# ScalarE's order around the first pair's distances: operands, one column rounding and both exponentials ahead of three gate roundings

## The chip, the cores and the metric

The kernel runs on the 8 cores of one Trainium2 chip. Each core handles 4 of the 32 graphs by itself, and no core talks to another. The metric is the device time in microseconds (us) of the slowest core, taken as a median of runs.

## The reference

For each of 32 graphs with 256 nodes and 128 features it computes a layer norm with ReLU, a gated update, a second layer norm with ReLU and an attention over a given adjacency. The change touches the first half only:

```python
h = relu(layernorm(x))
c = relu(bn(conv1d(h, conv1_w)));  x_conv = relu(bn(conv1d(c, conv2_w, taps=17)) + h)
s = h @ w_se.T + b_se;             dist = |s_n|^2 + |s_m|^2 - 2 s_n.s_m
A = exp(-dist);                    x_nmp = A @ relu(h @ w_msg.T + b_msg)
r, z, n from  [x_conv, x_nmp] @ w_ih.T  and  h @ w_hh.T     # "gates", f32 in split form
x = x + (1 - z) * n + z * h        # then the attention layer on x
```

## The kernel before

A core's four graphs b = 0..3 form two pairs, k = 0 and 1. The whole program is unrolled: each engine (TensorE, VectorE, ScalarE, GpSimd, SyncE) has one list of operations in an order written by hand, and each operation waits on semaphores for its inputs. So an operation that waits holds up all that follows in its engine's list, even what would be ready.

Products in full precision are made of three fast ones: an operand v is rounded to a high part (`*_rounded`, a copy to the type f32r), VectorE subtracts it from v to give the low part (`*_rest`), and TensorE adds hi\*hi, hi\*lo and lo\*hi. `gate_rounded(part)` does so for a third of the gate weights `g_w`, 128x384 values, and `gate_rest(part)` follows on VectorE. `h_rounded(b)` and `h_rest(b)` do it for the state columns `hT[b]`.

The distances of pair k take this path: VectorE writes the sides `lr`, TensorE transposes them (`lrT_(k)`, L1122), ScalarE copies them from PSUM into `dl` and `dr` in four activations of 16x256 (`dist_operands(k)`, L495), TensorE multiplies them (`dist(b)`, L1131), ScalarE takes the exponential into `edge[b]` (`exp_dist(b)`, L502), VectorE multiplies with the adjacency (`edge_product(b)`, L274) and TensorE adds up the messages (`nmp(b)`, L1139).

Graph 2 is under way behind it: `hT_(2)` (L1099) transposes its normed rows into PSUM, ScalarE's `h_cols(act, 2)` (L224) moves them to `hT[2]`, and TensorE's `conv1(2)` (L1105) multiplies them; ScalarE then makes `c1_cols(2)` (L473).

TensorE's list in this stretch is: `lrT_(0)`, 16 more products of the long convolution (`conv2_*`, L1146), `dist(0)`, `dist(1)`, `hT_(2)`, 13 `conv2_*` products, `conv1(2)`, further `conv2_*`, `gate_z_h(0)` (L1086 to L1088, needs `h_rest(0)` and `gate_rest(0)`), `hT_(3)`, `nmp(0)`, `nmp(1)`, `messages(2)`, `messages(3)`, `gate_z_n(0)` (needs `n_lo_(0)` and `gate_rest(1)`).

VectorE's list is: `h_rest(1)`, `odd_rest(1)`, `edge_product(0)`, `h_rest(0)` (L283), `gate_rest(0)`, `xn1_(3)`, `gate_rest(2)`, `edge_product(1)`, `hb_sum(0)`, `h_rounded(2)`, `hb_sum(1)`, `conv2_cols(0)`, `conv2_cols(1)`, `gate_rest(1)`, `n_lo_(0)` (L772).

The gate weights come with one DMA of 576 KB; `gate_rounded` waits for all of it.

Of the kernel before, what the change touches and what calls it, by code (L numbers as in the profile page):

```python
# [64 lines left out]
def build(nc, x0, x1_in, x23, adj, adj_t, front, bias, w_a, att_in, w_taps0, w_taps1, w_taps2, w_taps3, w_gates, out):  # L65
# [6 lines left out]
    with ctx:  # L72
# [78 lines left out]
        def ps_cols(n):  # L151
            return bank[:, n, 0:N]
# [4 lines left out]
        def ps_tiles(n):  # L157
            return bank[:, n, :].rearrange("p (t m) -> p t m", t=NT)
# [61 lines left out]
        def rounded(eng, out, in_):  # L220
            return eng.activation(out, in_, ACT.Copy) if eng is nc.scalar else eng.tensor_copy(out, in_)  # L221
# [5 lines left out]
        def h_cols(eng, b):  # L227
            eng.wait_ge(hT_mm, b + 1)
            positive(eng, hT[b][:, :], ps_cols(BANK_HT[b])).then_inc(hT_done[b], 1)
# [35 lines left out]
        def messages_out(eng, b):  # L265
            eng.wait_ge(msg_mm, b + 1)
            eng.wait_ge(emb_done, b + 1)
            positive(eng, msg[b][:, :, :], ps_tiles(BANK_MSG[b])[:, :, 0:D]).then_inc(msg_done[b], 1)
# [8 lines left out]
        def h_rounded(eng, b):  # L277
            eng.wait_ge(hT_done[b], 1)
            rounded(eng, h_hi[b][:, :], hT[b][:, :]).then_inc(h_split[b], 1)
# [60 lines left out]
        def gate_rounded(eng, part):  # L340
            eng.wait_ge(gate_loaded, 16)
            rounded(eng, g_wh[:, gate_parts[part], :], g_w[:, gate_parts[part], :]).then_inc(gate_split[part], 1)
# [125 lines left out]
        def _(act):  # L468
# [20 lines left out]
            def dist_operands(k):  # L489
                act.wait_ge(lrT_mm, k + 1)  # L490
                act.wait_ge(dist_padded, 1)
                for t in range(NT):
                    for a, side in enumerate((dl[k], dr[k])):
                        top = (NT * t + a) * Q
                        last = act.activation(  # L495
                            side[0:LR, :].rearrange("q (g t n) -> q g t n", g=G, t=NT)[:, :, t, :],
                            ps_cols(BANK_SIDES[k])[top:top + LR, :].rearrange("q (g n) -> q g n", g=G), ACT.Copy)
                last.then_inc(lrT_done, 1)

            def exp_dist(b):  # L500
                act.wait_ge(dist_mm, b + 1)
                act.activation(edge[b][:, :, :], ps_tiles(BANK_DIST[b]), ACT.Exp, scale=2.0).then_inc(ed_done, 1)  # L502
# [76 lines left out]
            sums_rounded(act, 3)  # L579
            odd_rounded(act, 1)  # L580
            messages_out(act, 0)
            gate_rounded(act, 2)
            h_rounded(act, 1)
            gate_rounded(act, 0)
            dist_operands(0)
            gate_rounded(act, 1)
            exp_dist(0)
            exp_dist(1)
            h_rounded(act, 0)
            h_cols(act, 2)  # L590
            c1_cols(2)
# [974 lines left out]
```

## Time and profile before

| | |
|---|---|
| time, median of 3 runs | 74.79 us (74.2 to 80.28) |
| the profiled execution | 73.74 us, spans of its cores 70.9 to 71.8 us |
| TensorE busy | 65.2 us of the span (91%) |
| VectorE busy | 58.8 us (82%) |
| ScalarE busy | 45.8 us (64%) |
| GpSimd busy | 15.5 us (22%) |
| chain that ended last | TensorE 59%, DMA 15%, ScalarE 9%, VectorE 4% |

A span runs from the first to the last instruction of a core; the time holds some 1.9 us more than the longest span. The chain is followed back from the last instruction, at each step to what released it. Busy shares are means over stages; what counts below is the order of single operations between 15 and 26 us.

### The profile page before, as it was taken

The numbers are of one execution on the slowest core, as the hardware profiler recorded it, in microseconds if no ns is written. First come the engines' busy times: TensorE is split into PE (matmuls) and PEld (weight loads), VectorE is DVE, ScalarE is ACT, GpSimd is POOL, SyncE is SP. The second block draws the span as 40 slices with busy tenths as digits, with TensorE's granted clock in tenths as the row PEclk, the third lists the DMA queues.
The fourth block names the chain that finished last, engine by engine and source line by source line (L and its number), as shares of the span: only waits on it lengthen the run. The fifth ranks groups of instructions, "written<-read, shape, count | busy, mean of one in ns | idle before, by whom it ended". The sixth has DMA issues, their size and how long they took to land.

```text
span 71.8 us, 1649 instructions; the slowest of 8 cores (70.9 to 71.8 us)
## 1 busy us (share of the span) xinstructions
PE 65.2 (91%) x466; PEld 60.8 (85%) x466; DVE 58.8 (82%) x221; ACT 45.8 (64%) x130; POOL 15.5 (22%) x56
## 2 busy tenths in 40 slices
PE   4998979998899999999999999999999999789800
PEld 4996869997899999999999999989999779687600
DVE  0089899999599996978995748988789999999970
ACT  0992599539953807499422540266959789999940
POOL 5878000409400000000005000600342343300000
PEclk9999999999999999999999999999999999999998
DMA  0988999998200000000000000000000000002122
GB/s 4 210 174 234 331 319 278 295 333 325 78 8 0 0 5 0 9 0 0 0 0 0 0 0 0 9 0 0 0 0 5 0 0 9 0 0 73 61 73 85
DMA packets 2788, 5.24 MB, mean 73 GB/s; under 512 B 315, under 2 KB 1500, under 8 KB 2780
## 3 DMA queue, kind: packets, MB, share of 16 engines
q1 hardware_dynamic: 2592, 4.99, 23.7%
q10 hardware_dynamic: 188, 0.15, 0.6%
q8 instruction: 4, 0.07, 0.3%
q14 instruction: 4, 0.03, 0.1%
HBM read 4.61 MB, written 0.52 MB: 72 GB/s over the span
## 4 chain that ended last, share of the span: by engine, by line
PE 59%; DMA 15%; ACT 9%; SPq 5%; DVE 4%; issue 3%; DVEq 1%
PE bank L1146 16%; DMA g_w<-w_gates_dram 15%; PE bank L1086 6%; PE bank L1087 6%; PE bank L1088 6%; PE bank L1139 5%; PE bank L1297 4%; ACT edge L550 3%; PE bank L1293 3%; PE bank L1131 2%; ACT xn L556 2%; PE bank L1115 1%; PE bank L1105 1%; ACT raw L221 1%; ACT dr L495 1%
## 5 line engine op out<-in xcount | busy, mean ns | idle before, releaser
L393 POOL TENSOR_TENSOR var<-mv,eps 128x2 f32<-128x2 f32 x4 | 1.0, 239 | 27.9 <-DVE mv L844 27.9
L1092 PE MATMUL bank<-bias_ones 128*128 128x128 f32 x24 | 5.4, 416 | 1.0 <-DVE bias_ones L905 1.0
L1092 PEld LDWEIGHTS bank<-bias_ones 128*128 128x128 f32 x24 | 5.1, 321 | 1.0 <-DVE bias_ones L905 1.0
L1146 PE MATMUL bank<-cv_hi,c_wl 128*128 128x256 f32 x34 | 5.4, 285 | 0.0
L1146 PE MATMUL bank<-cv_lo,c_wh 128*128 128x256 f32 x34 | 5.3, 286 | 0.0
L1318 PE MATMUL bank<-r_t,raw 128*128 128x128 f32 x32 | 4.9, 287 | 0.1
L1146 PE MATMUL bank<-cv_hi,c_wh 128*128 128x256 f32 x34 | 4.9, 283 | 0.0
L399 POOL TENSOR_TENSOR imag<-mag,half 128x2 f32<-128x2 f32 x4 | 2.8, 689 | 9.3 <-ACT adjT L540 9.3
L1318 PEld LDWEIGHTS bank<-r_t,raw 128*128 128x128 f32 x32 | 4.1, 191 | 0.6 <-ACT raw L221 0.6
L1146 PEld LDWEIGHTS bank<-cv_hi,c_wl 128*128 128x128 f32 x34 | 4.6, 189 | 0.0
L1146 PEld LDWEIGHTS bank<-cv_lo,c_wh 128*128 128x128 f32 x34 | 4.6, 189 | 0.0
L1146 PEld LDWEIGHTS bank<-cv_hi,c_wh 128*128 128x128 f32 x34 | 4.5, 189 | 0.0
L1297 PE MATMUL bank<-z_t 128*128 128x256 f32 x16 | 4.4, 389 | 0.0
L550 ACT ACTIVATE edge<-edge,rmin 128x256 f32<-128x256 f32 x8 | 4.0, 506 | 0.5 <-DVE rmin L877 0.5
L1139 PE MATMUL bank<-edge,msg 128*128 128x256 f32 x16 | 4.0, 384 | 0.0
L525 ACT ACTIVATE z_t<-bank,gate_b 128x256 f32<-128x256 f32 x4 | 1.9, 473 | 3.2 <-PE bank L1088 3.2
L677 DVE BATCH_NORM_STATS2 stat<-x_in 128x6 f32<-128x128 f32 x8 | 1.9, 280 | 2.5 <-DMA x_in<-x_dram 2.5
L1086 PE MATMUL bank<-n_hi,g_wh 128*128 128x256 f32 x12 | 3.9, 328 | 0.0
L1086 PE MATMUL bank<-h_hi,g_wh 128*128 128x256 f32 x12 | 3.9, 326 | 0.0
L1146 PE MATMUL bank<-cv_hi,c_sh 128*128 128x256 f32 x18 | 3.5, 292 | 0.5 <-issue 0.5
L1146 PE MATMUL bank<-cv_lo,c_sh 128*128 128x256 f32 x18 | 3.7, 299 | 0.0
L1146 PE MATMUL bank<-cv_hi,c_sl 128*128 128x256 f32 x18 | 3.7, 294 | 0.0
(182 smaller groups left out, 229.4 us busy)
## 6 DMA issues: line engine op xcount, KB each, us to landing
adjT<-adj_t_dram SPq DMA_DIRECT2D x2, 512.0 KB, 10.1
adj_in<-adj_dram SPq DMA_DIRECT2D x2, 512.0 KB, 13.0
raw<-w_taps_dram SPq DMA_DIRECT2D x3, 256.0 KB, 6.9
g_w<-w_gates_dram SPq DMA_DIRECT2D x1, 576.0 KB, 10.7
out_dram<-msg SPq DMA_DIRECT2D x4, 128.0 KB, 1.8
raw<-w_taps_dram SPq DMA_DIRECT2D x1, 320.0 KB, 5.9
x_in<-x_dram SPq DMA_DIRECT2D x1, 256.0 KB, 7.8
fronts<-front_dram SPq DMA_DIRECT2D x1, 137.0 KB, 3.7
```

Of the source, the lines that this page charges most:

```text
L399: pool.tensor_tensor(imag[b][:, :], mag2[b][:, :], half[:, 0, :], ALU.pow).then_inc(imag_done, 1)
L525: act.activation(z_t[b][:, :], ps_cols(BANK_ZI[b]), ACT.Tanh, scale=0.5, bias=gate_b[:, 1:2]).then_inc(z_t_done, 1)
L550: act.activation(att[b][:, t, :], att[b][:, t, :], ACT.Exp, scale=-1.0, bias=rmin[b][:, t:t + 1], accum_out=rsum[b][:, t:t + 1]).then_inc( ...
L1086: pe.matmul(out, w_hi, v_hi, start=start, stop=False, skip_group_check=shared)
L1087: pe.matmul(out, w_hi, v_lo, start=False, stop=False, skip_group_check=shared)
L1088: return pe.matmul(out, w_lo, v_hi, start=False, stop=stop, skip_group_check=shared)
L1092: pe.matmul(bank[:, n, 0:P], bias_ones[:, :].bitcast(fp32), bias_ones[:, :].bitcast(fp32), start=True, stop=True)
L1139: last = pe.matmul(ps_cols(BANK_NMP[b]), msg[b][:, m, :], edge[b][:, m, :], start=(m == 0), stop=(m == NT - 1))
L1146: last = pe.matmul(out, (w_lo if term == LH else w_hi)[:, m, :], (v_lo if term == HL else v_hi)[:, :, of], start=(start and n == 0), stop= ...
L1293: pe.matmul(ps_cols(BANK_XP[b]), a_w[:, :], h2T[b][:, :], start=True, stop=True).then_inc(xp_steps[b], 1)
L1297: pe.matmul(ps_cols(BANK_SCORE[NT * b + t]), xpT[b][:, t * P:(t + 1) * P], xpT[b][:, :], start=True, stop=True).then_inc(score_mm, 1)
L1318: last = pe.matmul(bank[:, BANK_PV[NT * b + t], 0:D], probT[b][:, m, t * P:(t + 1) * P], h2b[b][:, m, :], start=(m == 0), stop=(m == NT - 1))
```

## The change

Six calls in ScalarE's list change places; nothing is added or taken out, and no other engine's list changes. Before: gate 2, h_rounded(1), gate 0, dist_operands(0), gate 1, exponentials 0 and 1. After: dist_operands(0), h_rounded(1), exponentials 0 and 1, then gates 0, 2 and 1. The calls `h_rounded(act, 0)` and `h_cols(act, 2)` follow as before.

```diff
             messages_out(act, 0)
-            gate_rounded(act, 2)
+            dist_operands(0)
             h_rounded(act, 1)
-            gate_rounded(act, 0)
-            dist_operands(0)
-            gate_rounded(act, 1)
             exp_dist(0)
             exp_dist(1)
+            gate_rounded(act, 0)
+            gate_rounded(act, 2)
+            gate_rounded(act, 1)
             h_rounded(act, 0)
             h_cols(act, 2)
             c1_cols(2)
```

## Rows read from the trace of the kernel before

**Rows 1.** Cores: span and mean granted TensorE clock of three cores.
```profile
core 2: 71.6 us, clock 1.000
core 3: 71.8 us, clock 0.995
...
core 6: 71.1 us, clock 0.987
```
**Rows 2.** Page, the chain that ended last: shares of the span by engine.
```profile
PE 59%; DMA 15%; ACT 9%; SPq 5%; DVE 4%; issue 3%; DVEq 1%
```
**Rows 3.** Timeline, core 3, ScalarE: start and duration (us), line, tiles, idle and releaser.
```profile
15.49 0.52 ACT L221 ACTIVATE g_wh<-g_w 128x384 fp32r<-128x384 f32 x1 [1.85 <-DMA g_w<-w_gates_dram]
15.93 0.40 ACT L221 ACTIVATE h_hi<-hT 128x256 fp32r<-128x256 f32 x1
16.23 0.51 ACT L221 ACTIVATE g_wh<-g_w 128x384 fp32r<-128x384 f32 x1
16.64 0.36 ACT L495 ACTIVATE dl<-bank 16x256 fp32r<-16x256 f32 x1
...
17.79 0.38 ACT L495 ACTIVATE dr<-bank 16x256 fp32r<-16x256 f32 x1
...
18.76 1.09 ACT L502 ACTIVATE edge<-bank 128x512 f32<-128x512 f32 x2 [0.18 <-PE bank L1131]
...
20.03 0.39 ACT L224 ACTIVATE hT<-bank 128x256 f32<-128x256 f32 x1
```
**Rows 4.** Timeline, core 3, TensorE: transposed sides, distances, conv1(2).
```profile
15.44 0.38 PE L1122 MATMUL bank<-ident,lr 128*128 128x128 f32 x2
...
18.22 0.74 PE L1131 MATMUL bank<-dr,dl 128*128 128x256 f32 x4 [0.45 <-ACT dr L495]
...
20.58 0.60 PE L1105 MATMUL bank<-hT,fronts 128*128 128x256 f32 x2
```
**Rows 5.** Timeline, core 2, ScalarE: first operand copy, exponentials, h_rounded(0), h_cols(2).
```profile
16.43 0.37 ACT L495 ACTIVATE dl<-bank 16x256 fp32r<-16x256 f32 x1
...
18.62 1.09 ACT L502 ACTIVATE edge<-bank 128x512 f32<-128x512 f32 x2 [0.24 <-PE bank L1131]
19.59 0.42 ACT L221 ACTIVATE h_hi<-hT 128x256 fp32r<-128x256 f32 x1
19.89 0.39 ACT L224 ACTIVATE hT<-bank 128x256 f32<-128x256 f32 x1
```
**Rows 6.** Timeline, core 2, TensorE: transposed sides, distances, conv1(2), messages, first gate_n product.
```profile
16.01 0.38 PE L1122 MATMUL bank<-ident,lr 128*128 128x128 f32 x2
...
18.18 0.64 PE L1131 MATMUL bank<-dr,dl 128*128 128x256 f32 x4
...
20.44 0.59 PE L1105 MATMUL bank<-hT,fronts 128*128 128x256 f32 x2
...
22.17 1.97 PE L1139 MATMUL bank<-edge,msg 128*128 128x256 f32 x8
...
25.04 0.38 PE L1086 MATMUL bank<-n_hi,g_wh 128*128 128x256 f32 x1
```
**Rows 7.** Timeline, core 2, VectorE: h_rest(0), gate_rest(0), edge_product(1), n_lo_(0).
```profile
20.04 0.43 DVE L283 TENSOR_TENSOR h_lo<-hT,h_hi 128x256 fp32r<-128x256 f32 x1
20.38 0.55 DVE L346 TENSOR_TENSOR g_wl<-g_w,g_wh 128x384 fp32r<-128x384 f32 x1
...
21.83 0.69 DVE L274 TENSOR_TENSOR edge<-edge,adjT 128x512 f32<-128x512 f32 x1
...
24.55 0.42 DVE L772 TENSOR_TENSOR n_lo<-bank,n_hi 128x256 fp32r<-128x256 f32 x1
```
**Rows 8.** Timeline, core 6, TensorE: conv1(2).
```profile
19.87 0.60 PE L1105 MATMUL bank<-hT,fronts 128*128 128x256 f32 x2
```
**Rows 9.** Waits, core 2, TensorE: total us, times, longest us.
```profile
PE bank L1099 <- DVE xn L689: 1.5, 1, 1.5
```
**Rows 10.** Windows, core 2: stretch, length, busy by engine, granted clock, DMA, GB/s.
```profile
5.00:6.00 1.00, 0.20 (x2) 0.01 (x1) 0.73 (x6) 0.30 (x1) 0.91 (x3) 1.00 0.82 150
```

## Prediction

> **What bounds the kernel now.** I read the spans of the cores first, then the chain that ended last, then ScalarE, TensorE and VectorE side by side as timelines between 13 and 29 us, on several cores. The chain is TensorE's for 59% of the span [rows 2]: from the distances on, its list runs almost without a gap, so what delays it there comes out at the end. The cores confirm it. From the start of conv1(2) to the end of the span, core 2 takes 71.6 - 20.44 = 51.16 us, core 3 71.8 - 20.58 = 51.22 and core 6 71.1 - 19.87 = 51.23 [rows 1, 4, 6, 8]. So the span is the start of conv1(2) plus 51.2 us, whichever core, and the question is when conv1(2) starts.
>
> What starts it? On core 3 the gate weights land late: ScalarE idles 1.85 us for them and begins its first gate rounding at 15.49 [rows 3]. The transposed sides are in PSUM soon after 15.44, but the operand copies stand behind gate 2, the column rounding and gate 0 and start only at 16.64. TensorE idles 0.45 us before the distances at 18.22 [rows 3, 4]. That is the visible wait. On core 2 the weights are not late, the copies start 0.42 us after the transposes (16.01 to 16.43), and the distances at 18.18 follow TensorE's own work without idle time [rows 5, 6]. Both cores go on alike: conv1(2) starts 2.36 us behind the distances on core 3 and 2.26 on core 2.
>
> The second thing to see is how little room h_cols(2) has. conv1(2) reads its result. On core 3 h_cols(2) ends at 20.03 + 0.39 = 20.42, and conv1(2) starts at 20.58; on core 2 it ends at 20.28 and conv1(2) starts at 20.44 [rows 3 to 6]. With about 0.05 us from ScalarE's end to TensorE's start (17.79 + 0.38 = 18.17 to 18.22 [rows 3, 4]), the room is 0.16 - 0.05 = 0.11 us.
>
> **The change part by part.** The operand copies leave the wait for the gate weights. The price of a gate rounding in a row of activations is the step to the next start: 15.49 to 15.93 is 0.44, 16.23 to 16.64 is 0.41 [rows 3]; I take 0.43, so three are 1.29 us. Bounds: 3 x 0.41 = 1.23, and 3 x 0.52 = 1.56 if nothing overlaps.
>
> *Gain ahead.* The copies start 0.42 us behind the transposes wherever these are done, as on core 2. On core 3 that is 15.86 instead of 16.64. Core 2 has 18.18 - 16.01 = 2.17 us from transposes to distances [rows 6]; on core 3 that gives 15.44 + 2.17 = 17.61 instead of 18.22, a gain of 0.61. On core 2 the gain is nothing. The column rounding h_rounded(1) runs in the gap before the distances are made; its follower h_rest(1) on VectorE slips by under 0.2 us into time that VectorE has before edge_product(0), which waits for the exponential anyway. No DMA is issued in the moved calls, and the queues are not touched.
>
> *Loss behind.* The gates don't vanish: all three now lie between the exponentials and h_rounded(0), h_cols(2). Two of them stood in time in which nobody waited for ScalarE (before the sides were ready, on core 2), and the third under TensorE's distances. Core 2: the exponentials start at 18.62 as before, and the next activation at 19.59 [rows 5] is now gate 0. Then h_rounded(0) starts at 19.59 + 1.29 = 20.88, h_cols(2) 0.30 later at 21.18, it ends at 21.57, and conv1(2) starts at 21.62 instead of 20.44: +1.18 us. TensorE stands idle for these 1.2 us, for it reaches conv1(2) as before. Behind it wait the convolution's last products, gate_z_h(0), hT_(3), nmp(0), all of it.
>
> *VectorE.* h_rest(0) waits for h_rounded(0), which now ends at 20.88 + 0.42 = 21.30, so it starts at 21.33 instead of 20.04: +1.29. Behind it VectorE has no gap until n_lo_(0), which ends at 24.97 [rows 7] and would end at 26.26. gate_z_n(0) starts at 25.04 [rows 6], and would at 25.04 + 1.18 = 26.22 by TensorE's own list, but at 26.26 + 0.05 = 26.31 by n_lo_(0): another 0.09. Two other waits have room. gate_rest(0) ends at 20.93 + 1.29 = 22.22; gate_z_h(0) needs it, which with hT_(3) stands directly ahead of nmp(0), and nmp(0) moves from 22.17 to 23.35 [rows 6, 7]. edge_product(1) ends at 22.52 + 1.29 = 23.81, and nmp(1), the second half of the 1.97 us of messages, starts near 23.35 + 0.9 = 24.25. Nearly full TensorE work follows, so nothing gives time back; the low end of this edit is nothing, the high end 0.1 for a restart (the distances behind a stall took 0.74 us, without one 0.64 [rows 4, 6]).
>
> *Sum.* Core 2: +1.18 + 0.09 is 1.27, of which I take 1.25: span 71.6 + 1.25 = 72.85. Transposes to conv1(2) take 21.62 - 16.01 = 5.61 us in the new order. Core 3: 15.44 + 5.61 = 21.05 instead of 20.58, +0.47, span about 72.3. Core 6 stays below core 2 even at core 2's price: 71.1 + 1.25 = 72.35. The slowest is core 2 at 72.85, 1.05 above 71.8, so the profiled execution's 73.74 becomes 74.8. Its time is 1.05 below the median shown; the lower two of the three runs, 74.2 and 74.79, have their middle at 74.5, and I put 1.1 on that: 75.6 us, some 1.4% more.
>
> The page on ScalarE gives another size for the gates. The Trainium skill, "ScalarE: Activation LUTs", section "What ACT_TABLE_LOAD costs", has an ACTIVATE with immediate scale and bias at 186 ns plus 0.833 ns per element, and back-to-back ones overlapping by some 93 ns. By that page the estimate for a 128x384 rounding in a row is 0.413 us, three make 1.24, and the sum would be 0.05 lower; the trace's 0.52 and 0.51 for one [rows 3] agree with it, and the row's steps decide.
>
> **The rivals.**
> *A: faster, only the gain counts.* TensorE had idled for the operands on core 3, and this is gone; if h_cols(2) were still in time, core 3 would end 0.61 earlier, core 2 unchanged at 71.6, and the time would be about 0.2 lower, 73.5, or 74.3 on the scale of the runs. It decides if ScalarE's added work ahead of h_cols(2) is under the 0.11 us of room. For it: the idle 0.45 us. Against: 1.29 us against 0.11.
> *B: the loss is there but about half.* If in most executions the slowest core is one with late gate weights, as core 3 here, the added time is its +0.5: 75.0. For it: core 3 is the slowest of this execution. Against: core 2 is only 0.2 below it, loses 1.25 and then ends last.
> *C: slower by over 2%, through TensorE's clock.* The new idle stretch of 1.2 us could cost clock. Core 2 idled 1.5 us for its first normed rows, and the granted clock in that stretch is 1.00 [rows 9, 10], which is the 2.4 GHz level, so a stop as long as the new one cost nothing there, though early in the kernel. If it fell to the 1.2 GHz level, the products take twice as long: the work from conv1(2) to gate_z_n(0) is 25.04 - 20.44 = 4.6 us, and doubling a half of it to all of it adds 2.3 to 4.6, giving 78 to 80 us. The Trainium skill, "TensorE: Matmul & The Clock Gate", "What's actually happening", says that TensorE's clock is gated by its activity and that an idle engine falls from 2.4 to 1.2 GHz. By that rule case C is possible.
> *D: slower by over 2%, a wait behind the wait.* If gate_z_h(0), nmp(1) or the messages of graph 3 meet VectorE's lag of 1.29 with less room than I read, each adds a few tenths; 0.5 in all brings the loss to 1.6 us, 2.2%: 76.1 to 76.5. Against: the room of 0.4 us and more named above.
>
> **How the numbers follow.** Forecast 0.66, A 0.07, B 0.13, C 0.04, D 0.10. The likeliest gives 75.6; its own range is 75.0 to 76.2, from the bounds of the gates (-0.06, +0.27), the restart (0.1) and the place of the median. The whole range takes in B and D and leaves out C and most of A: 74.6 to 76.7. A measurement of this kernel can tell about 2%, or 1.5 us, from no change. C and D are above it and so is some of the forecast's upper side (0.04): slower 0.17. A and B are within it; faster by over 2% would need three times what TensorE idles here at the distances: 0.02. The rest, 0.81, is within 2%.
>
> **What would show it.** In the profile of the changed kernel: operand copies right behind the transposes on every core, by 0.42 us; the distances 2.17 us behind the transposes, with no idle ahead; gates in three steps of 0.43 behind the exponentials; TensorE idle about 1.2 us ahead of conv1(2) (L1105), released by ScalarE's hT; h_rest(0) late by about 1.3 on cores where the weights are early; conv1(2) 5.6 us behind the transposes and 51.2 to 51.4 us ahead of the end. The prediction is wrong if the stall at conv1(2) is under 0.8 us, if the 51.2 us grow by over 0.3, or if the granted clock falls behind the stall.

## The result: 1.0155 of the time before

The changed kernel takes 74.77 us (median of 20 runs, 74.47 to 75.95) against 73.75 us for the kernel before in as many runs: a ratio of 1.0155, 95% interval 1.0136 to 1.0174. It is slower, clearly, by about 1.1 us, and inside the 2% band. The profiled execution took 74.47 us with spans of 72.0 to 72.6 us; before they were 70.9 to 71.8. Ratios, their intervals and the mean spans below leave out the few executions that took over 1.5% longer than the shortest of their kernel, and medians do not; each run's ratio is taken to the kernel before as measured beside it (medians of 73.65 to 73.89 us).

The page of the changed kernel, slowest core (core 1), busy time and chain:

```profile
span 72.6 us, 1649 instructions; the slowest of 8 cores (72.0 to 72.6 us)
PE 64.5 (89%) x466; PEld 59.9 (83%) x466; DVE 58.6 (81%) x221; ACT 45.9 (63%) x130; POOL 17.9 (25%) x56
PE 64%; DVE 12%; DMA 9%; issue 5%; ACT 4%; SPq 2%; DVEq 1%
```

The work is the same, 1649 instructions, and TensorE is busy 0.7 us less than before in a span 0.8 longer: it waits, it does not work more. The chain is still TensorE's [rows 2]. ScalarE's timeline on that core, to be read against [rows 3, 5]; columns as there:

```profile
16.26 0.37 ACT L495 ACTIVATE dl<-bank 16x256 fp32r<-16x256 f32 x1 [2.15 <-PE bank L1122]
...
17.42 0.38 ACT L495 ACTIVATE dr<-bank 16x256 fp32r<-16x256 f32 x1
17.71 0.40 ACT L221 ACTIVATE h_hi<-hT 128x256 fp32r<-128x256 f32 x1
18.44 1.09 ACT L502 ACTIVATE edge<-bank 128x512 f32<-128x512 f32 x2 [0.33 <-PE bank L1131]
19.41 1.35 ACT L221 ACTIVATE g_wh<-g_w 128x384 fp32r<-128x384 f32 x3
20.65 0.41 ACT L221 ACTIVATE h_hi<-hT 128x256 fp32r<-128x256 f32 x1
20.96 0.38 ACT L224 ACTIVATE hT<-bank 128x256 f32<-128x256 f32 x1
22.13 0.57 ACT L473 ACTIVATE c<-bank,bn_b,bn_s 128x256 f32<-128x256 f32 x1 [0.79 <-PE bank L1105]
```

ScalarE now idles 2.15 us for the transposed sides, a stretch in which it had rounded two gates, and 0.33 us ahead of the exponentials. The three gates stand from 19.41 to the start of h_rounded(0) at 20.65, 1.24 us, and h_cols(2) behind them ends at 21.34. TensorE and VectorE on the same core, against [rows 6, 7]:

```profile
15.85 0.38 PE L1122 MATMUL bank<-ident,lr 128*128 128x128 f32 x2
...
18.00 0.64 PE L1131 MATMUL bank<-dr,dl 128*128 128x256 f32 x4
...
19.78 0.65 PE L1146 MATMUL bank<-cv_hi,c_wl 128*128 128x256 f32 x4
21.39 0.70 PE L1105 MATMUL bank<-hT,fronts 128*128 128x256 f32 x2 [0.97 <-ACT hT L224]
...
26.09 0.38 PE L1086 MATMUL bank<-n_hi,g_wh 128*128 128x256 f32 x1
```
```profile
19.29 0.70 DVE L274 TENSOR_TENSOR edge<-edge,adjT 128x512 f32<-128x512 f32 x1
21.10 0.43 DVE L283 TENSOR_TENSOR h_lo<-hT,h_hi 128x256 fp32r<-128x256 f32 x1 [1.11 <-ACT h_hi L221]
...
25.61 0.42 DVE L772 TENSOR_TENSOR n_lo<-bank,n_hi 128x256 fp32r<-128x256 f32 x1
```

Two new waits: TensorE 0.97 us for `hT` ahead of conv1(2), VectorE 1.11 us for `h_hi` ahead of h_rest(0). The distances at 18.00 follow TensorE's own work without idle time. Windows of core 1, columns as in [rows 10], show where the idle time lies and that the granted clock is at the 2.4 GHz level behind it:

```profile
20.00:22.00 2.00, 1.03 (x7) 0.77 (x6) 0.90 (x3) 1.34 (x4) 1.83 (x6) 1.00 0.00 0
22.00:30.00 8.00, 8.00 (x61) 7.69 (x60) 7.35 (x27) 3.96 (x11) 0.04 (x1) 1.00 0.00 1
```

### The profile page after: what moved, and what is told of

The parts are those of the page before. It is cut to its first block, busy times and chain, and to the rows that moved or that the text cites. A ratio compares the mean times of both kernels' runs of the same rounds, so it can differ in the third digit from the quotient of the medians.

```text
span 72.6 us, 1649 instructions; the slowest of 8 cores (72.0 to 72.6 us)
## 1 busy us (share of the span) xinstructions
PE 64.5 (89%) x466; PEld 59.9 (83%) x466; DVE 58.6 (81%) x221; ACT 45.9 (63%) x130; POOL 17.9 (25%) x56
## 2 busy tenths in 40 slices
DMA packets 2788, 5.24 MB, mean 72 GB/s; under 512 B 315, under 2 KB 1500, under 8 KB 2780
## 4 chain that ended last, share of the span: by engine, by line
PE 64%; DVE 12%; DMA 9%; issue 5%; ACT 4%; SPq 2%; DVEq 1%
PE bank L1146 23%; DMA raw<-w_taps_dram 9%; PE bank L1086 6%; PE bank L1087 6%; PE bank L1088 6%; PE bank L1139 5%; PE bank L1297 4%; PE bank L1293 3%; DVE edge L877 2%; ACT g_wh L221 2%; DVE xn L896 2%; PE bank L1105 2%; DVE msg L309 1%; ACT edge L502 1%; PE bank L1115 1%
## 5 line engine op out<-in xcount | busy, mean ns | idle before, releaser
L393 POOL TENSOR_TENSOR var<-mv,eps 128x2 f32<-128x2 f32 x4 | 1.0, 239 | 25.5 <-DVE mv L844 25.5
L381 POOL TENSOR_TENSOR var<-mv,eps 128x2 f32<-128x2 f32 x4 | 3.7, 936 | 9.4 <-DVE mv L683 9.4
L1092 PE MATMUL bank<-bias_ones 128*128 128x128 f32 x24 | 4.5, 363 | 1.0 <-DVE bias_ones L905 1.0
L1092 PEld LDWEIGHTS bank<-bias_ones 128*128 128x128 f32 x24 | 4.3, 274 | 1.0 <-DVE bias_ones L905 1.0
```

The lines of the kernel that those rows point to most:

```text
L381: pool.tensor_tensor(var1[:, of, :], mv1[:, of, :, 1], eps[:, of, :], ALU.add).then_inc(var1_done, 1)
L1092: pe.matmul(bank[:, n, 0:P], bias_ones[:, :].bitcast(fp32), bias_ones[:, :].bitcast(fp32), start=True, stop=True)
```

## The yardstick for the runs

Three distances, read on all eight cores from the timelines of one profiled execution each, carry the study. "Sides" is the start of lrT_(0) (L1122), and every entry is a range over cores, in us. The spans of all cores are on record for every execution as well, not only the profiled ones. The column "mean span" is their mean over cores and executions, less that of the kernel before (71.35 us, 62 executions); it is good to about 0.1 us or better.

| kernel | sides to distances | sides to conv1(2) | conv1(2) to end of span | mean span | ratio of time to before |
|---|---|---|---|---|---|
| before | 2.17 to 2.78 | 4.43 to 5.14 | 51.06 to 51.29 | 0 | 1 |
| changed | 2.13 to 2.17 | 5.53 to 5.56 | 51.12 to 51.24 | +1.09 | 1.0155 |
| cols_first | 2.13 to 2.17 | 4.39 to 4.44 | 52.54 to 52.79 | +1.45 | 1.0149 |
| round_first | 2.13 to 2.17 | 5.52 to 5.56 | 51.17 to 51.37 | +1.12 | 1.0128 |
| both_first | 2.14 to 2.17 | 4.40 to 4.44 | 51.42 to 51.64 | +0.29 | 1.0049 |
| spread | 2.14 to 2.17 | 4.42 to 4.43 | 51.16 to 51.26 | +0.02 | 0.9992 |
| one_gate | 2.13 to 2.17 | 4.70 to 4.74 | 51.14 to 51.38 | +0.38 | 1.0017 |
| two_gates | 2.13 to 2.17 | 5.11 to 5.15 | 51.13 to 51.41 | +0.76 | 1.0082 |
| operands_only | 2.13 to 2.17 | 5.24 to 5.26 | 51.15 to 51.42 | +0.80 | 1.0097 |
| late_before | 2.57 to 4.14 | 4.93 to 6.51 | 50.95 to 51.38 | +1.17 | 1.0185 |
| late_after | 2.13 to 2.22 | 5.53 to 5.61 | 51.23 to 51.46 | +1.25 | 1.0136 |
| late_spread | 2.16 to 2.17 | 4.43 to 4.44 | 51.16 to 51.42 | -0.01 | 0.9995 |

What is behind conv1(2) takes 51.2 us within 0.3, except where another wait has been moved there (cols_first, both_first). So each run splits into a piece ahead of conv1(2) and a piece behind it. The mean span of spread takes in its five further rounds.

## The experiments

Theory T: the three gates stand ahead of two consumers, h_cols(2), for which TensorE waits, and h_rounded(0), for which VectorE waits and through it TensorE's gate products. Each path alone carries the loss. The rivals: only one of the two costs; the gates cost by being late themselves; the loss is a step and not a dose.

**One path at a time.** cols_first:

```diff
             exp_dist(1)
+            h_cols(act, 2)
             gate_rounded(act, 0)
             gate_rounded(act, 2)
             gate_rounded(act, 1)
             h_rounded(act, 0)
-            h_cols(act, 2)
```

> The changed order, with h_cols(2) alone moved ahead of the three gate roundings; h_rounded(0) stays behind them. Theory T (two paths carry the loss: the columns to conv1(2), and h_rounded(0) through VectorE's list to the first gate_n product): conv1(2) is in time, 4.4 us behind the transposed sides, with no stall, but h_rest(0) is late by 1.24 + 0.30 = 1.5 us against before, TensorE waits at gate_z_h(0) and gate_z_n(0) instead, and the loss stays: 1.3 to 1.5 us over before, 75.1 us. Rival R (only the stall at conv1(2) costs): the loss is gone, within 0.2 us of before, 73.7 us.

Measured: 74.95 us, ratio 1.0149 (1.0094 to 1.0203). The rival R has fallen: the stall at conv1(2) is gone (4.39 to 4.44 us), and the time did not come back. Core 4, TensorE's waits (total us, times, longest us) and then VectorE's timeline:

```profile
PE bank L1086 <- DVE g_wl L346: 0.8, 1, 0.8
PE bank L1303 <- POOL imag L399: 0.7, 1, 0.7
...
PE bank L1086 <- DVE n_lo L772: 0.2, 1, 0.2
```
```profile
21.16 0.43 DVE L283 TENSOR_TENSOR h_lo<-hT,h_hi 128x256 fp32r<-128x256 f32 x1 [1.61 <-ACT h_hi L221]
21.50 0.55 DVE L346 TENSOR_TENSOR g_wl<-g_w,g_wh 128x384 fp32r<-128x384 f32 x1
```

VectorE waits 1.61 us for `h_hi`, gate_rest(0) comes behind it, and TensorE stands 0.8 us at gate_z_h(0) and 0.2 at gate_z_n(0): the piece behind conv1(2) grows from 51.2 to 52.5 and more, as T had it at both places.

round_first:

```diff
             exp_dist(1)
+            h_rounded(act, 0)
             gate_rounded(act, 0)
             gate_rounded(act, 2)
             gate_rounded(act, 1)
-            h_rounded(act, 0)
             h_cols(act, 2)
```

> The changed order, with h_rounded(0) alone moved ahead of the three gate roundings; h_cols(2) stays behind them. Theory T: VectorE is in time (h_rest(0) 4.0 us behind the transposed sides, as before), TensorE stalls at conv1(2) by 0.97 us as in the changed kernel, and the loss stays: 1.0 to 1.1 us over before, 74.8 us. Rival V (VectorE's lag is what costs, the idle TensorE is only its sign): within 0.3 us of before, 73.9 us.

Measured: 74.77 us, ratio 1.0128 (1.0076 to 1.0179). On core 0, whose sides are transposed at 15.67, VectorE is in time and TensorE is not:

```profile
19.70 0.42 DVE L283 TENSOR_TENSOR h_lo<-hT,h_hi 128x256 fp32r<-128x256 f32 x1
20.12 0.56 DVE L346 TENSOR_TENSOR g_wl<-g_w,g_wh 128x384 fp32r<-128x384 f32 x1
```

h_rest(0) starts 4.03 us behind the sides, as on core 2 before (20.04 - 16.01 [rows 6, 7]), but conv1(2) is 5.56 behind them, after 0.97 us of idle TensorE. Rival V has fallen too: VectorE's lag at h_rest(0) is not the only thing that costs. Either path is enough.

**Both paths freed.** both_first:

```diff
             exp_dist(1)
+            h_rounded(act, 0)
+            h_cols(act, 2)
             gate_rounded(act, 0)
             gate_rounded(act, 2)
             gate_rounded(act, 1)
-            h_rounded(act, 0)
-            h_cols(act, 2)
```

> The changed order, with h_rounded(0) and h_cols(2) both moved ahead of the three gate roundings. Theory T: no stall at conv1(2); gate 0 is rounded 0.6 us later than h_rounded(0) allows, gate_rest(0) starts 0.37 us later than before and c1_cols(2) 0.36 later, so early cores lose about 0.3 us and cores with late gate weights win some: 73.7 to 74.1 us. Rival G (gates rounded behind the exponentials cost by being late for TensorE's gate products, wherever the columns stand): the loss stays at 1.0 us, 74.8 us.

Measured: 73.85 us, ratio 1.0049 (1.0017 to 1.0082). Two thirds of the loss are gone. The rest, 0.3 to 0.4 us, is behind conv1(2) (51.4 to 51.6 against 51.2). On core 1 VectorE waits for gate 0 itself, and c1_cols(2) follows the gates with no idle time, 21.02 - 15.63 = 5.39 us behind the sides (before, 21.07 - 16.01 = 5.06 on core 2). The wait that TensorE then makes is for neither: it is for common_(0), the activation behind c1_cols(2), for which TensorE's list waits directly ahead of nmp(0):

```profile
20.35 0.56 DVE L346 TENSOR_TENSOR g_wl<-g_w,g_wh 128x384 fp32r<-128x384 f32 x1 [0.26 <-ACT g_wh L221]
```
```profile
19.78 1.36 ACT L221 ACTIVATE g_wh<-g_w 128x384 fp32r<-128x384 f32 x3
21.02 0.58 ACT L473 ACTIVATE c<-bank,bn_b,bn_s 128x256 f32<-128x256 f32 x1
21.47 0.58 ACT L507 ACTIVATE common<-bank,bn_b,bn_s 128x256 f32<-128x256 f32 x1
```
```profile
20.06 0.60 PE L1105 MATMUL bank<-hT,fronts 128*128 128x256 f32 x2
...
22.11 1.99 PE L1139 MATMUL bank<-edge,msg 128*128 128x256 f32 x8
```
```profile
PEld bank L1139 <- ACT common L507: 0.4, 1, 0.4
```

common_(0) ends at 22.05, and nmp(0) starts at 22.11, which is 2.05 us behind conv1(2) against 22.17 - 20.44 = 1.73 before [rows 6]. These 0.32 us are nearly the whole rest. TensorE's gate products are in time: gate_z_h(0) starts 1.17 us behind conv1(2) here (21.23) and 1.16 before (core 1, 21.09 - 19.93), so rival G has fallen. The gates stand ahead of a third consumer, common_(0), that theory T did not name.

**The gates where ScalarE idles.** spread:

```diff
             h_rounded(act, 1)
+            gate_rounded(act, 0)
             exp_dist(0)
             exp_dist(1)
-            gate_rounded(act, 0)
-            gate_rounded(act, 2)
-            gate_rounded(act, 1)
             h_rounded(act, 0)
             h_cols(act, 2)
+            gate_rounded(act, 2)
             c1_cols(2)
             common_(0)
+            gate_rounded(act, 1)
             n_rounded(act, 0)
```

> The changed order with the gates spread over ScalarE's idle stretches: gate 0 between h_rounded(1) and the exponentials (a gap of 0.75 us, of which h_rounded(1) takes 0.30), gate 2 behind h_cols(2) ahead of c1_cols(2) (a gap of 0.80), gate 1 behind common_(0) (a gap of 1.2). Theory T: nothing behind the distances is later than before, and cores with late gate weights keep the gain of up to 0.6 us ahead of them: 73.3 us, 0.2 to 0.6 below before. Rival N (the early operands bring nothing, as the slowest core is set by its x load): equal to before within 0.1 us.

Measured: 73.72 us, ratio 0.9992 (0.9958 to 1.0027), and in five rounds more:

> The kernel of the run named spread once more, in five rounds, to tell a gain of 0.2 us from none. Theory T as first put: 0.2 us or more below before, ratio under 0.998. Rival N (the slowest core is the one whose sides are late from the start, and there the gate weights are not late): ratio 0.998 to 1.001.

Measured: 73.70 us, ratio 0.9990 (0.9958 to 1.0021). The whole loss is undone, and the gain that I expected of it is not there: the ratio is the one that rival N gives, and a gain over 0.3 us is excluded. ScalarE's timeline of spread, core 1, shows where the gates went:

```profile
17.75 0.40 ACT L221 ACTIVATE h_hi<-hT 128x256 fp32r<-128x256 f32 x1
18.06 0.51 ACT L221 ACTIVATE g_wh<-g_w 128x384 fp32r<-128x384 f32 x1
18.59 1.09 ACT L502 ACTIVATE edge<-bank 128x512 f32<-128x512 f32 x2
19.56 0.42 ACT L221 ACTIVATE h_hi<-hT 128x256 fp32r<-128x256 f32 x1
19.87 0.39 ACT L224 ACTIVATE hT<-bank 128x256 f32<-128x256 f32 x1
20.13 0.54 ACT L221 ACTIVATE g_wh<-g_w 128x384 fp32r<-128x384 f32 x1
21.05 0.57 ACT L473 ACTIVATE c<-bank,bn_b,bn_s 128x256 f32<-128x256 f32 x1 [0.38 <-PE bank L1105]
21.51 0.56 ACT L507 ACTIVATE common<-bank,bn_b,bn_s 128x256 f32<-128x256 f32 x1
21.96 0.52 ACT L221 ACTIVATE g_wh<-g_w 128x384 fp32r<-128x384 f32 x1
```

Gates 2 and 1 fit their gaps. Gate 0 does not quite: the exponentials start 2.71 us behind the sides (15.88) and not 2.61 as on core 2 before, and h_cols(2) is 0.1 us later with them.

Why is there no gain? In the profile of the kernel before, four cores with late gate weights (3, 4, 5, 7) had the distances 2.35 to 2.78 us behind the sides and the others 2.17; in spread all have 2.14 to 2.17. My first reason was rival N's: the time is that of the slowest core, and in the two profiled executions of spread this is the core with the latest sides (core 5 at 16.09, span 71.7 us, and core 1 at 16.25, span 71.8), which gains nothing if its gate weights are not late beside its sides. The mean spans say that this is not all. The four late cores had conv1(2) 0.28 to 0.71 us later than the others, 0.2 us on the average of the eight, and a gain of that size on the average core should show even where the slowest core gains nothing. It does not (+0.02). The 0.1 us that gate 0 costs ahead of the exponentials hides a part of it at most. The other runs point the same way: the losses of the mean span, 1.09 us for the changed kernel, are those of a core whose weights were not late (5.55 - 4.43 = 1.12). So in most executions the weights are probably not as late as in the one profile of the kernel before, or cores where they are late have earlier sides; which of the two is not shown, as for the loads in their old order ScalarE's wait for them is recorded in that profile alone.

**The dose.** Two kernels are made from spread: one_gate puts gate 0 between the exponentials and h_rounded(0), two_gates gate 0 and gate 2. The diff of two_gates against spread; one_gate leaves gate 2 where it was:

```diff
             h_rounded(act, 1)
-            gate_rounded(act, 0)
             exp_dist(0)
             exp_dist(1)
+            gate_rounded(act, 0)
+            gate_rounded(act, 2)
             h_rounded(act, 0)
             h_cols(act, 2)
-            gate_rounded(act, 2)
             c1_cols(2)
```

> One gate rounding (gate 0) between the exponentials and h_rounded(0), gate 2 behind h_cols(2), gate 1 behind common_(0). Theory T: each gate ahead of the columns costs 0.41 us, less once the room of 0.11: conv1(2) 4.73 us behind the transposed sides instead of 4.43, 0.3 us over before, 74.0 us. Rival S (the loss is a step, from the stall of TensorE as such, not in proportion to the gates): either as before or the full 1.0 us.

> Two gate roundings (0 and 2) between the exponentials and h_rounded(0), gate 1 behind common_(0). Theory T: conv1(2) 5.14 us behind the transposed sides, 0.7 us over before, 74.4 us. Rival S: either as before or the full 1.0 us.

Measured: one_gate 74.12 us, ratio 1.0017 (0.9987 to 1.0048); two_gates 74.42 us, ratio 1.0082 (1.0055 to 1.0109). With 0, 1, 2 and 3 gates conv1(2) starts 4.43, 4.73, 5.14 and 5.55 us behind the sides: 0.30 for the first, 0.41 for each further one. The ratios follow: 0.9992, 1.0017, 1.0082, 1.0155. Rival S has fallen; for one gate the ratio alone cannot tell the loss from none, the distance on eight cores and the mean span (+0.38 us, then +0.76 and +1.09) can.

The 0.30 look like the room of 0.11 us and then the full price, but the mean span has nearly the full price, 0.38, from the first gate on. TensorE's weight loads for conv1(2), which the profile lists as PEld beside the products (PE), show why. Core 1, first the kernel before, then spread:

```profile
19.82 0.30 PEld L1105 LDWEIGHTS bank<-hT,fronts 128*128 128x128 f32 x2
19.93 0.59 PE L1105 MATMUL bank<-hT,fronts 128*128 128x256 f32 x2
```
```profile
20.31 0.30 PEld L1105 LDWEIGHTS bank<-hT,fronts 128*128 128x128 f32 x2
20.31 0.69 PE L1105 MATMUL bank<-hT,fronts 128*128 128x256 f32 x2
```

Before, h_cols(2) ends at 19.39 + 0.39 = 19.78 on this core, the weight load starts 0.04 us later, and the product 0.11 after it, when TensorE is through with the product ahead. So the load already started as soon as the columns were there, and the 0.11 us were no room. In spread the columns are 0.1 us later: load and product start together, conv1(2) keeps its place, but its two products take 0.69 us instead of 0.59, and nmp(0) starts 1.83 us behind conv1(2) instead of 1.73. A gate ahead of h_cols(2) therefore costs its 0.41 us at nmp(0), a part of it behind the start of conv1(2), where the distance in the table does not count it.

**The operands alone.** operands_only:

```diff
             messages_out(act, 0)
+            dist_operands(0)
             gate_rounded(act, 2)
             h_rounded(act, 1)
             gate_rounded(act, 0)
-            dist_operands(0)
             gate_rounded(act, 1)
             exp_dist(0)
             exp_dist(1)
```

> The order of before with dist_operands(0) alone moved to the front; gate 2, h_rounded(1), gate 0 and gate 1 then stand between the operands and the exponentials. Theory T: the distances come 2.17 us behind the transposed sides, but the exponentials start only 0.42 + 1.43 + 3 x 0.41 + 0.30 = 3.4 us behind these instead of 2.6, and conv1(2) 5.1 behind them instead of 4.43: 0.65 us over before, 74.5 us. Rival E (early operands are a gain, and only exponentials ahead of the gates harm): at or below before, 73.6 us.

Measured: 74.31 us, ratio 1.0097 (1.0069 to 1.0125). Early operands with the gates behind them lose, as T says; rival E has fallen. The size is a little over mine: conv1(2) comes 5.25 us behind the sides, not 5.1. Core 7, ScalarE (sides at 15.64):

```profile
17.50 0.51 ACT L221 ACTIVATE g_wh<-g_w 128x384 fp32r<-128x384 f32 x1
17.91 0.40 ACT L221 ACTIVATE h_hi<-hT 128x256 fp32r<-128x256 f32 x1
18.22 0.92 ACT L221 ACTIVATE g_wh<-g_w 128x384 fp32r<-128x384 f32 x2
19.16 1.09 ACT L502 ACTIVATE edge<-bank 128x512 f32<-128x512 f32 x2
```

The last gate ends at 19.14 and the exponential starts at 19.16: the rounding ahead of the exponential takes its full length here and not the 0.41 of a step. So the exponentials start 3.52 us behind the sides, and not 3.4.

**When the gate weights are late.** late_before and late_after are the kernel before and the changed one with two loads of SyncE's list exchanged:

```diff
-            sp.dma_start(g_w[:, :, :], w_gates).then_inc(gate_loaded, 16)
             sp.dma_start(adjT[1][:, :, :], adj_t[1]).then_inc(adjT_loaded[1], 16)
+            sp.dma_start(g_w[:, :, :], w_gates).then_inc(gate_loaded, 16)
```

> The kernel before with the load of the gate weights issued behind that of the second pair's transposed adjacency (512 KB, about 1.5 us at 330 GB/s). Theory T: the gate weights land 1.5 us later, so ScalarE's gate 2, and the operand copies behind it, start about 1.2 us later on the mean core, conv1(2) starts 5.1 us behind the first gate rounding: 1.2 to 1.5 us over before, 75.1 us. Rival F (other engines have enough room for it): within 0.3 us of before.

> The changed kernel with the same later load of the gate weights. Theory T: its gates start only 3.6 us behind the transposed sides, about 19.1 us, and the weights are there by 17: the same as the changed kernel, 74.8 us, and so 0.3 us or more under late_before: the order pays when the weights are late. Rival: it loses as much as late_before does, 76.0 us.

Measured: late_before 75.37 us, ratio 1.0185 (1.0114 to 1.0257); late_after 74.99 us, ratio 1.0136 (1.0088 to 1.0185). The old order loses 1.4 us by the ratio and 1.2 by the mean span, as expected. Core 6 of late_before, ScalarE, and the wait that it makes for TensorE:

```profile
16.67 0.53 ACT L221 ACTIVATE g_wh<-g_w 128x384 fp32r<-128x384 f32 x1 [2.85 <-DMA g_w<-w_gates_dram]
17.10 0.40 ACT L221 ACTIVATE h_hi<-hT 128x256 fp32r<-128x256 f32 x1
17.41 0.51 ACT L221 ACTIVATE g_wh<-g_w 128x384 fp32r<-128x384 f32 x1
17.82 0.36 ACT L495 ACTIVATE dl<-bank 16x256 fp32r<-16x256 f32 x1
```
```profile
PE bank L1131 <- ACT dr L495: 1.4, 1, 1.4
```

The changed order is blind to the later load, 5.53 to 5.61 us from sides to conv1(2). By the ratios it is now the faster of the two by 0.4 us, but each rests on three executions, the intervals overlap, and by the mean spans it is 0.1 us the slower: that the changed order pays when the weights are late is not shown. The spread order with the same late load settles what early operands are worth:

> The spread order (operands first, gate 0 ahead of the exponentials, gates 2 and 1 in later gaps) with the later load of the gate weights. Theory T: early operands are worth time only when the weights are late; here they are, by 1 to 2 us, but gate 0 starts 2.2 us behind the transposed sides, 17.7 us, when they have landed (15.8 to 16.9 in the run late_before). So nothing is lost: 73.8 us, ratio 1.000 to 1.005, against 1.0185 for late_before. Rival: the later load costs something beside the operand copies, and 0.5 us or more remains.

Measured: 73.66 us, ratio 0.9995 (0.9966 to 1.0023), with conv1(2) 4.43 us behind the sides on every core. Its interval lies clear of late_before's: with late weights, early operands with the gates spread save 1.2 to 1.4 us; with the loads as they were, nothing that can be told.

No version here is faster than the kernel before by more than the measurement tells; spread equals it and, unlike it, loses nothing with the one later load of the gate weights that was tried.

## Why the prediction was right, and where it was off

- *The span is the start of conv1(2) plus 51.2 us.* Right: 51.12 to 51.24 in the changed kernel.
- *The operand copies 0.42 us behind the transposes, the distances 2.17 behind them, no idle time ahead.* Right on all eight cores: 0.41 on core 1 (15.85 to 16.26), 2.13 to 2.17. A gain on cores with late weights does not show in the time, nor in the mean span of spread.
- *The gates cost 0.43 each, 1.29 in all.* A little too much: 1.24 (19.41 to 20.65). The estimate from the Trainium skill, "ScalarE: Activation LUTs", "What ACT_TABLE_LOAD costs", was 0.413 a piece; the trace agrees with it better than with the value that I chose between two rows. With 0.11 us taken off, conv1(2) comes 1.13 later, and measured are 5.55 - 4.43 = 1.12 against my 1.18.
- *The room of 0.11 us ahead of conv1(2).* Wrong as a mechanism, with little harm to the sum. The weight load used these 0.11 us, and what conv1(2) gains in its start it loses in its length.
- *VectorE adds 0.09 through n_lo_(0).* The size came, the cause is not shown. n_lo_(0) ends at 26.03 and gate_z_n(0) starts at 26.09, 4.70 us behind conv1(2) instead of 4.60. But the 0.10 are there already at nmp(0), 23.22 - 21.39 = 1.83 against 1.73 [rows 6]: conv1(2) took 0.70 us instead of 0.59. VectorE's lag at n_lo_(0), (25.61 - 15.85) - (24.55 - 16.01) = 1.22 us, is the same as TensorE's, 1.12 + 0.10, and TensorE shows no idle time there. In cols_first VectorE's path shows by itself. At the end of the span the 0.10 can't be told from the differences between cores.
- *TensorE idles 1.2 us.* The record shows 0.97. On core 1 conv1(2) would have started at 15.85 + 4.43 = 20.28, and the modelled end of the product before it is 20.43, so the idle time counts 0.15 us less than the delay of conv1(2), which is the 1.12.
- *The slowest core adds 1.05 us.* The ratio gives 0.0155 x 73.75 = 1.14, the medians 1.02, the mean span 1.09. The number is right, the way to it in part luck: it is 1.25 on core 2, which is 0.15 too much, less the 0.2 by which core 3 was ahead in the one profile, and no such lead shows over many executions.
- *The time.* The forecast of 75.6 is 0.8 above the measured 74.77, and its own range of 75.0 to 76.2 was missed; only the whole range, made wider for the rivals, takes it in. Nearly all of this is the place of the median: I took 74.5 for the kernel before from two runs, and twenty have 73.75. On that base the same 1.1 gives 74.85. The chances had a slip: C, D and the 0.04 add up to 0.18 and not 0.17.
- *Rivals.* A (gain only) fell. B (half the loss, by the core with late weights) fell: its 75.0 is near the measured time, but only through the base of 74.5; the added time is 1.1 us and not 0.5. C fell: behind the 0.97 us of idle TensorE the granted clock is 1.00 in the windows above. The Trainium skill, "TensorE: Matmul & The Clock Gate", "What's actually happening", has an idle engine drop to 1.2 GHz; no drop is seen behind these 0.97 us. D fell: the messages and gate products had the room.

## What to carry to other kernels

Before moving work behind a released operation, list what stands behind its new place in the same list, and for each the slack of its consumer: here three consumers (h_cols(2), h_rounded(0) and common_(0)) had 0.1 us or less against 1.24 us of moved work, and freeing one of the first two alone gave nothing back. A wait seen in one profile is worth what it costs over many executions; the spans of all cores, averaged, tell it better than the slowest core's time. Work that somebody needs later goes into the gaps that the engine has (0.75, 0.80 and 1.2 us here), one piece per gap; the gap of 0.75 us, with 0.30 taken, was about 0.1 too short for a gate. And the start of a product is not its cost: look at the weight load ahead of it too.

## What was not expected of the hardware

The same rounding of 128x384 costs a step of 0.41 us ahead of another rounding and 0.53 ahead of an exponential, twice seen (18.06 to 18.59 in spread, 0.94 for the last two in operands_only: 18.22 to 19.16). That the exponential reads PSUM is not the reason alone, as c1_cols(2) reads PSUM too and follows three gates after 1.24 us in both_first (19.78 to 21.02). What else sets it apart was not tried.

A product whose operand comes just in time takes 0.1 us more, with or without idle time ahead of it: conv1(2) has 0.70 us in the changed kernel behind 0.97 us of idle time, and 0.69 in spread with none in the record, against 0.59 before. In both, its weight load starts together with it and not 0.11 us earlier. The distances of core 3 before (0.74 against 0.64 [rows 4, 6]) are the same case: there too the load starts with the product, at 18.22, and on core 2, at 18.06, 0.12 us ahead of it.
